# A two-layer vision tower on one core: attention transposes over 100 rows instead of 128, four projection matmuls moved ahead of the last heads, and the last expert slot's down product in two column halves

## What was changed

Three edits. (1) The transposes of the softmax weights and of the heads read partitions 0 to 99 and give 100 columns. (2) The output projection of attention 1's second half writes banks 2 and 3 instead of 6 and 7, so that one of its four parts can stand ahead of the last heads; the layer norm's way back uses banks 4 and 5 instead of 2 and 3. (3) In the last slot the down product is made in two column halves in banks 6 and 1, and VectorE adds and takes statistics of each half by itself.

```diff
+ROWS = 64 + SEQ
-        ystats, ymv, yrstd = sm(6), sm(2 * SLOTS), sm(SLOTS)
+        ystats, ymv, yrstd = sm(12), sm(2 * SLOTS), sm(SLOTS)
+        def projected(n, H):
+            return 2 if n == 2 and H else model(n, H)
         def third(H, m):
-            return 2 + m if H == 0 else (2, 6)[m]
+            return 4 + m if H == 0 else (2, 6)[m]
+        def y_bank(part):
+            return 1 if part else 6
...
# slot_norm, VectorE
-                dve.wait_ge(y_done, s + 1)
-                V.tensor_tensor(y, bank(6)[:, 0:D], y, ALU.add).then_inc(y_sum, 1)
-                dve.wait_ge(y_sum, s + 1)
-                link(V.bn_stats(ystats, y))
-                link(V.bn_aggr(ymv[:, 2 * s:2 * s + 2], ystats))
+                n = halves(s)
+                w = D // n
+                for part in range(n):
+                    at = slice(part * w, (part + 1) * w)
+                    dve.wait_ge(y_done, s + part + 1)
+                    V.tensor_tensor(y[:, at], bank(y_bank(part))[:, 0:w], y[:, at], ALU.add).then_inc(y_sum, 1)
+                    dve.wait_ge(y_sum, s + part + 1)
+                    last = V.bn_stats(ystats[:, 6 * part:6 * part + 6], y[:, at])
+                link(last)
+                link(V.bn_aggr(ymv[:, 2 * s:2 * s + 2], ystats[:, 0:6 * n]))
...
# weights
-                        last = tr(into[:, j * P:(j + 1) * P],
-                                  soft[:, n % 2, 2 * t:2 * t + 2, :].rearrange("p a b -> p (a b)"), ident)
+                        last = tr(into[:, j * P:j * P + ROWS],
+                                  soft[0:ROWS, n % 2, 2 * t:2 * t + 2, :].rearrange("p a b -> p (a b)"),
+                                  ident[0:ROWS, 0:ROWS])
...
# heads
-                        last = tr(into[:, at:at + P], osb[:, n % 2, r, c * P:(c + 1) * P], ident)
+                        last = tr(into[:, at:at + ROWS], osb[0:ROWS, n % 2, r, c * P:(c + 1) * P],
+                                  ident[0:ROWS, 0:ROWS])
...
# end of attention 1
+            def second_half_out(s, m):
+                pe.wait_ge(ring_free, ring[("o", SETS + s)] + 1)
+                for k in range(DC):
+                    last = mm(ps[:, projected(2, 1) + m, (s - 2) * 4 * SEQ:(s - 1) * 4 * SEQ],
+                              wo_sb[:, k, m * P:(m + 1) * P], oT[:, k, s * 4 * SEQ:(s + 1) * 4 * SEQ],
+                              start=(k == 0), stop=(k == DC - 1))
+                if s == SETS - 1:
+                    last.then_inc(down_done, 1)
+
+            second_half_out(2, 0)
             heads(2 * SETS - 1)
-            for s in range(2, SETS):
-                pe.wait_ge(ring_free, ring[("o", SETS + s)] + 1)
-                of = slice((s - 2) * 4 * SEQ, (s - 1) * 4 * SEQ)
-                for m in range(DC):
-                    for k in range(DC):
-                        last = mm(ps[:, model(2, 1) + m, of], wo_sb[:, k, m * P:(m + 1) * P],
-                                  oT[:, k, s * 4 * SEQ:(s + 1) * 4 * SEQ], start=(k == 0), stop=(k == DC - 1))
-                    if s == SETS - 1:
-                        last.then_inc(down_done, 1)
+            second_half_out(2, 1)
+            for m in range(DC):
+                second_half_out(3, m)
...
# slot_down (TensorE); halves(s) is 2 for the last slot and 1 for the others
+                n, w = IC // halves(s), D // halves(s)
+                for first in range(0, IC, n):
+                    pe.wait_ge(hmT_out, s + 1 + first // n)
+                    for part in range(halves(s)):
+                        into = bank(y_bank(part))
+                        for k in range(first, first + n):
+                            begin = DOWN0 + k * D + part * w
+                            mm(into[0:PART, 0:w], hmT[:, s % 2, k, 0:PART], ex[:, bass.ds(expert[s] * EW + begin, w)],
+                               start=(k == 0), stop=(k == IC - 1))
+                            last = mm(into[PART:SLOT, 0:w], hmT[:, s % 2, k, PART:SLOT],
+                                      ex[:, s * EW + begin:s * EW + begin + w], start=(k == 0), stop=(k == IC - 1))
+                        if first + n == IC:
+                            last.then_inc(y_done, 1)
```

More of the change, by code:

```diff
@@ L926, in residual @@
                     s = 1.0 if scale is None else scale(m)
-                    V.scalar_tensor_tensor(xT[:, m, cols(H)], ps[:, model(n, H) + m, 0:HALF], s, hT[:, m, cols(H)],
+                    V.scalar_tensor_tensor(xT[:, m, cols(H)], ps[:, projected(n, H) + m, 0:HALF], s, hT[:, m, cols(H)],
                                            ALU.mult, ALU.add).then_inc(x_ready, 1)
@@ L1381, in down @@
                             wait(k)
-                        last = mm(ps[:, model(n, H) + m, 0:HALF], w[:, k, m * P:(m + 1) * P], src[:, k, cols(H)],
+                        last = mm(ps[:, projected(n, H) + m, 0:HALF], w[:, k, m * P:(m + 1) * P], src[:, k, cols(H)],
                                   start=(k == 0), stop=(k == depth - 1))
```

## The program it belongs to

```python
h = patches @ W_proj.T + b_proj + pos_emb
h = layernorm(h + attn0(h))   # 16 heads of 16, 4 kv heads, RoPE, causal; then W2 @ silu(W1 @ out)
h = layernorm(h + ffn0(h))    # ternary weights, a low-rank part, relu squared
h = layernorm(h + attn1(h))   # 16 heads of 16, RoPE, causal; out @ Wout
n = layernorm(h) * ln_w + ln_b
# mixture of 8 experts, one per token (argmax), inner width 512, and a shared expert
h = layernorm(h + routed(n) + shared(n))
```

## Baseline

| | |
|---|---|
| time, median of 3 | 258.87 us (258.82 to 259.61) |
| profiled execution | 259.35 us, span 257.5 us |
| mean granted TensorE clock | 0.997 |
| busy: PE, DVE, ACT, POOL | 243.7, 156.4, 94.1, 62.8 us |
| chain that ended last, by engine | PE 74%, DVE 12%, ACT 5%, issue 4%, POOL 3% |
| share of that chain: transposes of the weights (L1293), of the heads (L1326) | 2.8%, 2.0% |
| transposes of the weights | 128, 17.6 us busy |
| transposes of the heads | 32, 5.2 us busy |

### One profiled run, no edit

The page is one execution under the profiler, slowest core; times in us unless marked ns, Lnnn a source line. Parts: engine busy times, 40 slices in busy tenths (PEclk is TensorE's granted clock), DMA queues, the critical chain, the costliest instruction groups (busy, mean ns, idle before and its releaser), DMA issues.

```text
span 257.5 us, 5810 instructions
## 1 busy us (share of the span) xinstructions
PE 243.7 (95%) x2348; PEld 173.8 (67%) x2348; DVE 156.4 (61%) x347; ACT 94.1 (37%) x208; POOL 62.8 (24%) x91
## 2 busy tenths in 40 slices
PE   8999999999999999999998999799999999999980
PEld 3776787888778868987656878788777344444440
DVE  0147877896694476677969764886833235444451
ACT  1151686434200859722648463013301122222230
POOL 8100000020001037651000000378350373222223
PEclk9999999999999999999999999999999999999998
DMA  7960000039900320009900000699127242000000
GB/s 232 377 272 0 3 5 3 1 103 420 424 36 0 130 117 0 0 8 351 408 3 3 5 4 0 250 403 237 27 79 208 70 109 43 15 14 11 18 15 13
DMA packets 10345, 28.45 MB, mean 110 GB/s; under 512 B 2300, under 2 KB 7552, under 8 KB 8656
## 3 DMA queue, kind: packets, MB, share of 16 engines
q1 hardware_dynamic: 8256, 24.48, 26.4%
q0 software_dynamic: 1056, 2.23, 3.2%
q10 hardware_dynamic: 1008, 1.38, 1.5%
HBM read 25.26 MB, written 3.28 MB: 111 GB/s over the span
## 4 chain that ended last, share of the span: by engine, by line
PE 74%; DVE 12%; ACT 5%; issue 4%; POOL 3%; POOLq 1%; DVEq 0%
PE ps L1655 11%; PE ps L1382 7%; PE ps L1581 6%; PE ps L1409 5%; PE ps L1682 4%; PE ps L1588 4%; PE ps L1234 4%; PE ps L1312 4%; PE ps L1200 4%; PE ps L1293 3%; PE ps L1281 2%; PE ps L1262 2%; PE ps L1326 2%; ACT late L582 2%; PE ps L1272 2%
## 5 line engine op out<-in xcount | busy, mean ns | idle before, releaser
L1655 PE MATMUL ps<-ex,soft 128*64 x64 | 30.2, 599 | 0.0
L1657 PE MATMUL ps<-ex,soft 128*64 128x512 f32 x64 | 30.2, 599 | 0.0
L1293 PE MATMUL ps<-cst,soft 128*128 128x128 f32 x128 | 17.6, 279 | 1.5 <-ACT ex L567 0.5
L1183 DVE SCALAR_TENSOR_TENSOR big<-big,ps 128x512 f32<-128x512 f32 (+1 forms) x9 | 5.6, 628 | 18.5 <-ACT big L739 18.5
L1581 PE MATMUL ps<-hT,sh 128*128 128x288 f32 x64 | 16.7, 412 | 0.1
L1293 PEld LDWEIGHTS ps<-cst,soft 128*128 128x128 f32 x128 | 13.7, 141 | 4.6 <-ACT late L582 2.6
L750 ACT ACTIVATE oT<-ps 128x512 f32<-128x512 f32 (+1 forms) x9 | 4.9, 550 | 31.9 <-PE ps L1671 31.7
L1655 PEld LDWEIGHTS ps<-ex,soft 128*64 128x64 f32 x64 | 8.1, 137 | 12.5 <-issue 11.6
L1312 PEld LDWEIGHTS ps<-ex,late 128*64 128x64 f32 x512 | 15.6, 138 | 1.4 <-issue 1.4
L1312 PE MATMUL ps<-ex,late 128*64 128x34 f32 x512 | 16.5, 225 | 0.0
L582 ACT ACTIVATE late<-ps 128x288 f32<-128x288 f32 x32 | 13.0, 410 | 9.2 <-PE ps L1293 8.7
(11 more groups left out here) (210 smaller groups left out, 543.2 us busy)
## 6 DMA issues: line engine op xcount, KB each, us to landing
ex<-in_experts SPq DMA_DIRECT2D x8, 1536.0 KB, 10.6
w_sb<-in_w SPq DMA_DIRECT2D x2, 1024.0 KB, 6.6
ex<-in_patches SPq DMA_DIRECT2D x6, 288.0 KB, 6.0
sh<-in_shared SPq DMA_DIRECT2D x1, 1536.0 KB, 6.5
slot_in<-late SPq DMA_DIRECT2D x8, 128.5 KB, 14.1
soft<-slot_in SPq DMA_DIRECT2D x8, 128.5 KB, 2.3
sh<-in_w_fc SPq DMA_DIRECT2D x1, 1024.0 KB, 6.7
ex<-in_w_proj SPq DMA_DIRECT2D x1, 1024.0 KB, 6.9
```

The lines of the kernel that those rows point to most:

```text
L1293: last = tr(into[:, j * P:(j + 1) * P], soft[:, n % 2, 2 * t:2 * t + 2, :].rearrange("p a b -> p (a b)"), ident)
L1655: mm(into[0:PART, :], xsT[:, s % 2, k, 0:PART], ex[:, bass.ds(expert[s] * EW + begin, INNER)], start=(k == 0), stop=(k == DC - 1))
L1657: last = mm(into[PART:SLOT, :], xsT[:, s % 2, k, PART:SLOT], ex[:, s * EW + begin:s * EW + begin + INNER], start=(k == 0), stop=(k == DC - 1))
```

## Expected

The prediction took the attentions as bound by a two-bank PSUM ring alternating TensorE transposes and ScalarE copies. Transposes 1.5 us, projection 0.5 us and last slot nothing sum to 2.0 us: 258.9 to 256.9 us, range 256.0 to 257.9 us.

## Timing with the edit

Run time went down by 0.89%.

| | before | changed |
|---|---|---|
| time, median of 6 | 259.27 us (258.82 to 260.95) | 257.14 us (256.83 to 257.58) |
| ratio, 95% interval | | 0.9911 [0.9888, 0.9934] |
| span of the profiled execution | 257.5 us | 255.3 us |
| busy: PE, DVE, ACT, POOL | 243.7, 156.4, 94.1, 62.8 us | 239.8, 156.5, 93.2, 63.1 us |
| transposes of the weights, of the heads | 17.6, 5.2 us | 14.7, 4.5 us |

A forecast was written before the change was run, and what follows sets the result against it.

The forecast's parts named there:

- What one transpose saves: In both attentions' transposes of the softmax weights, 28 columns fewer give about 25 ns each, 0.1 us per group of four.
- How much of it reaches the end: On the two-bank PSUM ring's chain in both attentions, 19 groups save 1.9 us; 1.5 us counted after softmax or copies.
- The projection: Behind the last heads, a quarter of the output projection's 16 matmul records moves into TensorE's wait for VectorE, saving 0.5 us.
- The last slot: At the kernel's end, an earlier variance finds GpSimd held by the previous slot's store until 252.03 us; counted as nothing.
- The way to slower: Last slot's half-width matmuls take as long as full ones, adding about 1.5 us; attention gives nothing; about 259.9 us; slower 0.03.

## Review

### Why the prediction was right, and where a term was off

**The main cause of the gain is the shorter transposes.** With 100 rows and columns for 128 in the transposes of softmax weights and heads, and nothing else changed, the kernel took 257.82 us for 259.34 us (ratio 0.9929 [0.9898, 0.9960]); the whole change took 257.14 us for 259.27 us (0.9911 [0.9888, 0.9934]). Without the transposes the rest of the change (the projection's move and the last slot's halves) took 258.84 us for 259.34 us (0.9986 [0.9969, 1.0004]). In the traces, the stretch from the first rotation to the last heads' transposes became 1.55 us shorter with the short transposes alone, and not shorter with the rest alone (136.17 for 136.11 us).

**That the total came so close is partly luck.** The forecast was 2.0 us and the medians gave 2.1 us. By stretches of the traces the change is worth 1.80 us; 0.43 us of the difference of the two profiled spans lay ahead of the first changed instruction.

**What one transpose saves: right.** It had been read off two neighbouring transposes with 96 and 128 moving columns, 246 and 276 ns, as 25 ns for 28 columns. Measured: 279 to 256 ns for the weights, 286 to 262 ns for the heads, so 23 and 24 ns, and 0.09 us for a group of four. The page "TensorE: Matmul & The Clock Gate" of the Trainium skill, section "PE-mode transpose", says of a full bf16 transpose that the access latency, modelled, makes up most of its duration (173 of about 275 ns). The trace agrees: 22% fewer columns, in float32, took only 8% off the duration of one. Columns and rows shrank together here, so the runs do not tell which of them counts.

**How much of it reaches the end: right.** The chain of waits went transposes, copy, transposes, so the prediction let a group of four save 0.1 us, 19 groups 1.9 us, and took off something for softmax, 1.5 us. Measured on the way to the last heads: 1.53 us in the changed kernel, 1.55 us with the transposes alone. A group went from 0.67 to 0.58 us. Of the 40 groups only about half stand on the chain, so the prediction was right to count 19 and not 40. With the transposes alone TensorE's busy time between the first rotation and the last heads fell by 3.48 us (131.36 to 127.88), and its idle time rose by 1.93 us. (In the changed kernel the busy time fell by 2.79 us only, since the projection's four records, 0.76 us, came into this stretch.) That 1.5 us was hit so closely is luck in part: the 0.4 us taken off for softmax and copies was a judgement and not worked out.

Followed from group to group, the lead of the changed kernel grows in steps of 0.09 us, and within a set of images every second group of the ring adds none, as it did not stand on the chain. The lead is lost again where VectorE's work ends last. The 0.28 us of the first set of attention 0 goes whole, for the second set waits there for rotation, maximum and subtraction on VectorE and the exponent on ScalarE. In attention 1 the 0.27 us gained in the first set and the first half of the second goes as well: ScalarE's copy stands behind another copy on ScalarE, of the rotated keys, which waits for VectorE. The kernel before, and then the changed one (the 0.66 us of "issue" are that other copy):

```profile
141.12 0.77 DVE late L832
...
141.94 0.66 issue
...
143.04 1.09 PE ps L1293 x8
```

```profile
139.90 0.77 DVE late L840
...
140.71 0.66 issue
...
141.82 0.91 PE ps L1306 x8
```

At these transposes the lead is back at 0.79 us (1.22 us less the 0.43 us of the start), what it was at the start of attention 1.

A smaller part, 0.09 us, is lost at the maximum and subtraction of the softmax, once in each attention. The kernel before, in attention 0:

```profile
36.21 0.82 PE ps L1281 x53
37.03 0.59 PE ps L1326 x4
37.62 1.99 PE ps L1312 x64
39.61 0.75 PE ps L1272 x4
```

and the changed kernel at the same place:

```profile
35.61 0.83 PE ps L1294 x53
...
36.46 1.37 DVE small L854
...
37.85 1.43 DVE soft L862 x2
...
39.33 0.42 PE ps L1285 x2
```

Before, TensorE's own work (scores, transposes of the heads, values) came last; now the maximum and the subtraction of the softmax on VectorE do, and what the heads' transposes save there is not seen. Up to the scores ahead of it the changed kernel leads by 0.60 us, and at the scores behind it by 0.61 us (0.43 us of both is the start).

**The projection: right in direction, the term was mis-sized.** The prediction let a quarter of the output projection's matmuls, 0.5 us, vanish into the wait ahead of the last heads. They did move there (0.76 us, in a wait that shrank from 1.15 to 0.47 us), but from the last heads to VectorE's residual only 0.22 us came off without the shorter transposes (2.68 to 2.46 us), 0.27 us with them. The step that failed was to take the stretch behind the heads as bound by TensorE alone. Its second part needs ScalarE's copy of these same heads; before, twice as many matmuls of the first part covered that copy, and now the weight load waits 0.20 us for it (the copy ends at 162.27 us, the load starts at 162.32 us). With the wait and the restart behind it the last eight records took 1.26 us, without the shorter transposes, where the pace of the kernel before gives 0.99 us. So 0.49 us saved less 0.27 us lost leaves the 0.22 us.

**The last slot: right that it gives nothing.** Sum and statistics of the last slot in two column halves were to make the variance ready earlier, but GpSimd was taken to be held by the store of the slot before until after that. From the end of the last gate to the end both kernels took 9.61 us. The variance was ready after 3.85 us for 3.98 us, and GpSimd took it up after 4.16 us in both. The cause is shown: with GpSimd's root of the last slot ahead of that store, it followed the variance after 0.08 us and not 0.31 us. The end did not come earlier by that order (9.70 us), since the two stores then stood back to back. The overlap also saves less than it seems: with the root ahead of the store the halves made the variance ready 0.14 us earlier, since a half-width sum took 0.27 to 0.29 us and a whole one 0.42 us. So the sums of two halves take 0.14 us more than one whole sum, and their statistics (0.29 us each for 0.43 us) 0.15 us more. The Trainium skill's page "VectorE: DVE Perf Modes", section "The TRN2 errata — SBUF-src ops pay a fixed extra latency per instruction", gives 120 cycles plus one per element at 0.96 GHz from PSUM to SBUF, by which, as an estimate, a half is 0.26 us and a whole 0.39 us. The trace agrees within 0.03 us for these sums, which read one operand from PSUM and one from SBUF.

**The way to slower did not come.** The half-width matmuls of the last slot were feared to take as long each as the full ones. In the changed kernel they start 0.11 us apart, pair by pair, and the full ones 0.21 us, and TensorE needed 2.41 us of busy time behind the last gate for 2.39 us.

### What to carry to other kernels

Where a chain of waits alternates between two engines over a ring of buffers, a saving on either counts in full per beat, but only for the groups on the chain (here about half of them): count those, take the saving per group, and expect what was gained to be lost where a third engine's own chain ends last. Before work is moved into a wait, look at what it covered where it stood. And cut two traces at the same instructions before a span difference is explained: here 0.43 of 2.2 us lay ahead of the first changed instruction.

### What was not expected of the hardware

The start of the kernel, the same instructions in all kernels here, took from 26.21 to 27.18 us up to the first rotation, a spread of 0.97 us, nearly half of what the change gives. In the profiled execution of the changed kernel the chain of waits holds a load of attention weights near its start (7.12 us), in those of the other kernels it starts with TensorE's first matmuls. What sets the spread was not looked into.
